# Filling the values' block diagonal tiles by DMA from one row tile

### What does this kernel compute?

```python
mixed = where(vm, x @ v_qkv, x @ l_qkv)              # vm: which expert a token goes to
q, k, v = split(mixed, 3)                            # 16 heads of 16
q, k = apply_rotary(q, k)
ctx = softmax(q k^T / 4, causal) @ v                 # per sequence and head
hidden = residual + where(vm, ctx @ v_dense, ctx @ l_dense)
cq = rms_norm(hidden) @ cq_w
ck, cv = split(encoder_outputs @ ckv_w, 2)           # 16 heads of 8
hidden = hidden + (softmax(cq ck^T / sqrt(8)) @ cv) @ cdense_w
hidden = hidden + expert_mlp(rms_norm(hidden))
```

### Which lines change?

The values of a pair are written once, rows as tokens, into one row tile (`v_row`, `cv_row`) whose columns of ones are set at the start, by one DVE and one ACT instruction over 128 rows. Four DMAs per tile then move the four 64-row halves into the block diagonal tiles. The value columns of the two weights are reordered on the host so that all first heads of the pairs of heads come before all second ones; the matmul reads its 34 or 18 columns as two pieces. Two semaphores of `shift` become one, and the initial memsets of ones are fewer.

```diff
+        v_row, cv_row = sb("v_row", 2 * HH * (HD + 1)), sb("cv_row", 2 * HH * (CHD + 1))
...
+        def values_of(ap, w):
+            return ap.rearrange("p (h d) -> p h d", d=w)
...
+            def move(dst, src, w, done):
+                half = HH * w
+                for b in range(2):
+                    for r in range(2):
+                        sp.dma_start(dst[b][64 * r:64 * r + 64, r * half:(r + 1) * half],
+                                     src[64 * b:64 * b + 64, r * half:(r + 1) * half]).then_inc(done, 16)
+            def move_v(j, p):
+                sp.wait_ge(v_evac, j + 1)
+                after(sp, pv_ready, 2 * (j - 1))
+                move(vbd[p], v_row, HD + 1, v_moved)
+            def move_cv(j, p):
+                sp.wait_ge(cv_copied, j + 1)
+                after(sp, pv2_ready, 2 * (j - 1))
+                move(vbd2[p], cv_row, CHD + 1, cv_moved)
...
             def body(do):
                 do(fetch, 0)
+                do(move_cv, 2)
                 do(store, 4)
+                do(move_v, 2)
...
                 act.wait_ge(ckv_ready, j + 1)
-                after(act, pv2_ready, 2 * (j - 1))
-                for b in range(2):
-                    for r in range(2):
-                        last = sc.activation(heads(vbd2[p][b][:, :], CHD + 1)[64 * r:64 * r + 64, :, r, 0:CHD],
-                                             heads(B[4][:, P:2 * P], CHD)[64 * b:64 * b + 64, :, r, :], ACT.Copy)
-                last.then_inc(cv_copied, 1)
+                after(act, cv_moved, 64 * j)
+                sc.activation(values_of(cv_row[:, :], CHD + 1)[:, :, 0:CHD], values_of(B[4][:, P:2 * P], CHD), ACT.Copy).then_inc(cv_copied, 1)
...
                 dve.wait_ge(lpart_done[2], j + 1)
-                lv = heads(l_part[:, 2 * D:3 * D], HD)
-                for b in range(2):
-                    rows = slice(64 * b, 64 * b + 64)
-                    for r in range(2):
-                        last = ve.scalar_tensor_tensor(heads(vbd[p][b][:, :], HD + 1)[64 * r:64 * r + 64, :, r, 0:HD],
-                                                       heads(B[1][:, 0:D], HD)[rows, :, r, :], scal[p][rows, 0:1],
-                                                       lv[rows, :, r, :], ALU.mult, ALU.add)
-                last.then_inc(v_evac, 1)
+                after(dve, v_moved, 64 * j)
+                ve.scalar_tensor_tensor(values_of(v_row[:, :], HD + 1)[:, :, 0:HD], values_of(B[1][:, 0:D], HD), scal[p][:, 0:1],
+                                        values_of(l_part[:, 2 * D:3 * D], HD), ALU.mult, ALU.add).then_inc(v_evac, 1)
...
-                                         values[b][:, m * w:(m + 1) * w], start=True, stop=True)
+                                         values[b][:, :].rearrange("p (s n d) -> p n s d", s=2, n=HH)[:, m, :, :], start=True, stop=True)
...
                     if h == 0:
-                        pe.wait_ge(v_evac, j + 1)
+                        pe.wait_ge(v_moved, 64 * j + 64)
...
                     pe.wait_ge(p2T_copied[h], j + 1)
+                    if h == 0:
+                        pe.wait_ge(cv_moved, 64 * j + 64)
```

More of the change, by code:

```diff
@@ L218, in build @@
         kexp_done = sem("kexp_done")
-        s_sc, mx_done, sub_done, p_done, pT_ready, pT_copied = (two(sem, n) for n in (
-            "scores_ready", "mx_done", "sub_done", "p_done", "pT_ready", "pT_copied"))
+        s_sc, sub_done, p_done, pT_ready, pT_copied = (two(sem, n) for n in (
+            "scores_ready", "sub_done", "p_done", "pT_ready", "pT_copied"))
         (h1T_ready, h1T_copied, cqT_ready, cqT_copied, kexp2_done, pv2_ready, rden2_done, catt_done,
@@ L225, in build @@
         s_passed = sem("score_operands_passed")
-        s_sc2, mx2_done, sub2_done, p2_done, p2T_ready, p2T_copied = (two(sem, n) for n in (
-            "scores2_ready", "mx2_done", "sub2_done", "p2_done", "p2T_ready", "p2T_copied"))
+        mx_done, mx2_done = sem("mx_done"), sem("mx2_done")
+        v_moved, cv_moved = sem("v_moved"), sem("cv_moved")
+        s_sc2, sub2_done, p2_done, p2T_ready, p2T_copied = (two(sem, n) for n in (
+            "scores2_ready", "sub2_done", "p2_done", "p2T_ready", "p2T_copied"))
         h2_stored, slot_stored = two(sem, "h2_stored"), two(sem, "slot_stored")
@@ L270, in tiles @@
             body(TILES - 1, 0)
-        def heads(ap, w):
-            return ap.rearrange("p (n r w) -> p n r w", r=2, w=w)
+        def values_of(ap, w):
+            return ap.rearrange("p (h d) -> p h d", d=w)
         def once(j):
@@ L359, in _ @@
                     n += 1
-            pool.wait_ge(s_init, n)
-            for bufs, w in ((vbd[0], HD), (vbd[1], HD), (vbd2[0], CHD), (vbd2[1], CHD)):
-                for t in bufs:
-                    for r in range(2):
-                        gp.memset(heads(t[:, :], w + 1)[64 * r:64 * r + 64, :, r, w:w + 1], 1.0).then_inc(s_init, 1)
-                        n += 1
+            for t in (v_row, cv_row):
+                gp.memset(t[:, :], 1.0).then_inc(s_init, 1)
+                n += 1
             pool.wait_ge(s_init, n)
@@ L541, in _ @@
             act.wait_ge(s_vec, 80)
-            act.wait_ge(s_init, 28)
+            act.wait_ge(s_init, 14)
             sc.activation(bias_w[:, :], hid[:, 0:D], ACT.Copy).then_inc(bias_split, 1)
@@ L791, in _ @@
             ve.tensor_tensor(bias_lo, bias_raw, bias_w[0:1, :].bitcast(F32), ALU.subtract).then_inc(bias_split, 1)
-            dve.wait_ge(s_init, 28)
+            dve.wait_ge(s_init, 14)
             def split_qkv(k):
@@ L856, in shift @@
                 ms = m[:, h * HH:(h + 1) * HH]
-                ve.tensor_reduce(ms, s3, AX.X, ALU.max).then_inc(m_done[h], 1)
-                dve.wait_ge(m_done[h], n)
+                ve.tensor_reduce(ms, s3, AX.X, ALU.max).then_inc(m_done, 1)
+                dve.wait_ge(m_done, 2 * n + h - 1)
                 ve.tensor_tensor(s3, s3, ms.unsqueeze(2).to_broadcast([P, HH, SEQ]), ALU.subtract).then_inc(done[h], 1)
@@ L1082, in _ @@
             product(B[2][:, 0:D], [(wmem[:, k * P:(k + 1) * P], wg2_raw[:, k * D:(k + 1) * D]) for k in range(KT)]).then_inc(s_pe_set, 1)
-            pe.wait_ge(s_init, 28)
+            pe.wait_ge(s_init, 14)
             def split3(dst, xhi, xlo, whi, wlo, width, k_tiles, col, wait_low, end=True):
@@ L1211, in step @@
                     if once(j):
-                        pe.wait_ge(s_init, 31)
+                        pe.wait_ge(s_init, 17)
                     pe.wait_ge(qT_copied, j + 1)
@@ L1444, with by_side @@
     experts = ("v", "l")
+    def by_side(w, d):
+        return w.reshape(-1, HH, 2, d).transpose(0, 2, 1, 3).reshape(w.shape[0], -1)
+    for e in experts:
+        w = v[f"{L1}{e}_qkv"]
+        v[f"{L1}{e}_qkv"] = np.concatenate([w[:, :2 * D], by_side(w[:, 2 * D:], HD)], 1)
+    w = v[L1 + "ckv_w"]
+    v[L1 + "ckv_w"] = np.concatenate([w[:, :DC], by_side(w[:, DC:], CHD)], 1)
     qkv = np.stack([k_tiles(v[f"{L1}{e}_qkv"]).reshape(P, KT, 3, D) for e in experts], 3)
```

### Where does the old version spend its time?

The page is one execution under the profiler, slowest core; times in us unless marked ns, Lnnn a source line. Parts: engine busy times, 40 slices in busy tenths (PEclk is TensorE's granted clock), DMA queues, the critical chain, the costliest instruction groups (busy, mean ns, idle before and its releaser), DMA issues.

```text
span 918.8 us, 23404 instructions
## 1 busy us (share of the span) xinstructions
PE 833.0 (91%) x7263; PEld 680.8 (74%) x7264; DVE 652.4 (71%) x1427; ACT 499.8 (54%) x1429; POOL 504.1 (55%) x1040
## 2 busy tenths in 40 slices
PE   4499999999999999999999999999759999999994
PEld 3367777767777777777677777777449999999994
DVE  3678888888888888888888888887524454444541
ACT  3356666666666666666666666665423343433431
POOL 2455456555556555565555565556235666666662
PEclk9989999999999999999999999999969999999998
DMA  6001111100011100001111011000001111111110
GB/s 213 23 25 30 31 30 32 57 29 29 29 29 46 41 29 29 29 30 57 29 29 29 29 51 36 29 29 6 13 24 36 35 40 34 40 40 34 40 40 17
DMA packets 29501, 33.91 MB, mean 37 GB/s; under 512 B 5440, under 2 KB 26882, under 8 KB 29474
## 3 DMA queue, kind: packets, MB, share of 16 engines
q1 hardware_dynamic: 25250, 25.01, 9.0%
q0 software_dynamic: 4224, 8.56, 3.0%
HBM read 25.14 MB, written 8.55 MB: 37 GB/s over the span
## 4 chain that ended last, share of the span: by engine, by line
PE 41%; DVE 40%; issue 9%; ACT 5%; DMA 2%; SPq 1%; POOL 0%; ACTq 0%; POOLq 0%; DVEq 0%
PE bank L1093 28%; PE bank L1100 9%; DVE mx L857 9%; DVE bank L859 5%; DVE vbd L931 4%; DVE rot L939 4%; DVE x L908 4%; PE bank L1243 4%; DVE p0n L889 3%; ACT p L581 3%; DVE l_att L963 2%; DVE qk L919 2%; DVE att L867 1%; DVE h L983 1%; ACT x1hi L563 1%
## 5 line engine op out<-in xcount | busy, mean ns | idle before, releaser
L441 POOL TENSOR_TENSOR rot<-qk,trig 128x256 f32<-128x256 f32 x64 | 58.7, 937 | 111.9 <-DVE qk L919 111.9
L859 DVE TENSOR_TENSOR bank<-bank,mx 128x512 f32<-128x512 f32 x128 | 89.5, 700 | 4.4
L857 DVE TENSOR_REDUCE mx<-bank 128x8 f32<-128x512 f32 x128 | 87.4, 683 | 3.4 <-PE bank L1291 2.4
L387 POOL TENSOR_TENSOR tick<-nhalf 1x1 f32<-1x1 f32 x261 | 54.2, 207 | 65.0 <-DVE probs L1043 41.8
L1100 PEld LDWEIGHTS bank<-cst,probs 128*128 128x128 f32 x512 | 58.8, 141 | 40.8 <-issue 22.7
L1093 PE MATMUL bank<-mlp_hi,dense_hi 128*128 x264 | 87.8, 335 | 1.4 <-DVE dense_lo L1037 1.1
L1093 PE MATMUL bank<-qkv_hi,x1hi 128*128 128x512 f32 x192 | 85.0, 443 | 0.0
L459 POOL TENSOR_TENSOR kexp<-ckT,cst 128x1024 f32<-128x1024 f32 x32 | 61.5, 1922 | 42.9 <-PE bank L1291 42.9
L1100 PE MATMUL bank<-cst,probs 128*128 128x128 f32 x512 | 80.9, 281 | 3.9 <-ACT probs L670 3.0
L1093 PE MATMUL bank<-mlp_lo,dense_hi 128*128 x264 | 84.4, 322 | 0.0
L395 POOL TENSOR_TENSOR rstd<-v,nhalf 128x1 f32<-128x1 f32 x129 | 72.9, 565 | 10.1
(11 more groups left out here) (220 smaller groups left out, 2497.8 us busy)
## 6 DMA issues: line engine op xcount, KB each, us to landing
xcT<-in_xcT SPq DMA_DIRECT2D x32, 192.0 KB, 2.4
mlp_raw<-in_mlp_w SPq DMA_DIRECT2D x32, 134.0 KB, 2.4
xin<-in_x SPq DMA_DIRECT2D x32, 128.0 KB
h_rows<-h SPq DMA_DIRECT2D x32, 128.0 KB, 1.7
cin<-in_ctx SPq DMA_DIRECT2D x32, 64.0 KB
mlp_lo<-in_qkv_w SPq DMA_DIRECT2D x2, 768.0 KB, 7.5
mlp_lo<-in_l_w SPq DMA_DIRECT2D x1, 640.0 KB, 4.5
kself<-h_rows,gi POOLq DMA_INDIRECT x33, 2.9
```

The source lines that it names most:

```text
L387: gp.tensor_tensor(tick[:, n:n + 1], nhalf[0:1, :], nhalf[0:1, :], ALU.add)
L441: gp.tensor_tensor(dst[:, :, lo:lo + HD // 2], src[:, :, hi:hi + HD // 2], trig[:, HD + lo:HD + lo + HD // 2].unsqueeze(1).to_broadcast([P ...
L857: ve.tensor_reduce(ms, s3, AX.X, ALU.max).then_inc(m_done[h], 1)
L859: ve.tensor_tensor(s3, s3, ms.unsqueeze(2).to_broadcast([P, HH, SEQ]), ALU.subtract).then_inc(done[h], 1)
```

### How fast was the old version?

| | |
|---|---|
| median of three runs | 920.72 us |
| the profiled execution's own time | 920.6 us |
| its span in the trace | 918.8 us |
| busy over the span | PE 833.0, PEld 680.8, DVE 652.4, ACT 499.8, POOL 504.1 us |
| busy in the stretch from 100 to 620 us (attention part) | PE 492.41, DVE 441.70, ACT 334.75, POOL 296.06 of 520 us |
| busy in the stretch from 700 to 900 us (MLP part) | PE 200.00, DVE 98.49, ACT 80.84 of 200 us |

### What was expected?

The prediction took a chain mostly through DVE's fixed order, with PE nearly full beside it, to bound each attention turn. About 0.7 us saved per turn, 22 us in all, gave 899 us, range 889 to 912.

### Did it help?

Change in run time: -0.2%.

The kernel after takes 919.0 us (median of 8 runs, 917.52 to 920.02) against 920.73 us before: a ratio of 0.998, with a 95% interval of 0.9971 to 0.9989. The change is 0.2% faster, 1.7 us; 22 us were forecast, and the time lies outside the range of 889 to 912 us.

What follows compares the result with a forecast made beforehand.

Steps and rivals of the forecast that it cites:

- Four instructions into one save 0.95 us of DVE per turn: Values' write into vbd: four DVE instructions, 1.43 us together, become one of 0.48 us; at most 30 us over 32 turns.
- ACT's shorter copies bring little: ACT's four instructions filling vbd are not among the chain's lines, so shortening them should bring little; no size given.
- The moves are hidden: Eight added DMA issues per turn, 0.33 us each on SyncE; four plus landing take under 4 us, values used a turn later.
- The chain of waits gives 24 us, two thirds of the write's 4%: DVE's vbd write holds 4% of the 918.8 us chain, 37 us; two thirds of that, 24 us, would go.
- PE waits for DVE 0.37 us before the first layer's scores and 0.43 us before the product with p0T: PE's waits behind the vbd write limit the gain to 0.8 us per turn, 26 us; about 0.7 taken, 22 us.

### Why was the prediction wrong?

The main cause: the time that the shorter write saved on DVE was lost a few instructions later, in the normalisation of the first layer's probabilities (p0n), because that instruction cannot finish before GpSimd's expansion of the cross keys does, and the expansion starts when PE has done with the tile that it overwrites. In each of the 27 turns from 100 to 620 us p0n ended 0.14 to 0.16 us behind the expansion, before the change and after it. In the stretch from 100 to 620 us the values' write fell from 37.6 to 12.9 us and p0n rose from 21.8 to 37.6 us. With the expansion put behind p0n, p0n took 0.29 us instead of 1.39 and the kernel 896.22 us instead of 919.0; the kernel before, changed in the same way, took 906.37 us instead of 920.7. So the write's saving was there, 10 us with the expansion out of the way against 1.7 us with it.

Even the 10 us are less than half of the 22 that were forecast. What holds the rest was not tested; in the shortened kernel with the expansion out of the way the chain that ended last spends 71% on PE, and in the turn looked at PE comes to p0n only 1.25 us after its end. Two other causes of the outcome were tried and set aside: without the moves the kernel still took 916.76 us, and with the MLP weights' load issued first in its turn, so that ACT no longer waited for it, 919.07 us.

Point by point:

- **Four instructions into one save 0.95 us of DVE per turn.** Right: four of 0.348 us became one of 0.479 us, 0.91 us less.
- **ACT's shorter copies bring little.** In keeping with the traces, not tested by itself: ACT is busy 24.5 us less over the span, and in the stretch from 100 to 620 us its waits for PE grew, ahead of its copy `x1hi` from 27.8 to 44.3 us and ahead of its copy `l_part` from 8.6 to 29.7 us.
- **The moves are hidden.** Right but for a small remainder: without them the kernel took 916.76 us, and over the whole span of the kernel after PE waited for a move once, for 0.2 us. The price of an issue was too low, though: the median issue of a move took 0.59 us of SyncE's queue and not 0.33, so four of them (2.4 us) and the landing (1.9 us) take some 4.3 us and not under 4.
- **The chain of waits gives 24 us, two thirds of the write's 4%.** Wrong. The chain says what ran last at each point, not what would run last if that were gone. Beside DVE's path from the write to p0n ran another that was just as long: PE's scores and projections, the cross scores, the expansion on GpSimd, the end of p0n. Since DVE's waiting for GpSimd lay inside p0n's duration, the chain of the kernel before called it work of DVE.
- **PE waits for DVE 0.37 us before the first layer's scores and 0.43 us before the product with p0T (p0n transposed), 0.8 us per turn to be had, of which 0.7 are taken, 22 us.** This is the step that failed: it lets what stands behind the write in DVE's order move up with it, and gives p0n no other wait than that order. A turn took 19.42 us before and 19.38 us after, 0.04 us less and not 0.7. The 0.37 us is idle time of the weight loading, not of the matmuls; it is there in the kernel after too (9.9 us in 27 turns, 10.1 before), with DVE no longer named as its releaser. The 0.43 us is a real gap, but it hangs on p0n, which still ended with the expansion. It stayed to the tenth: the waits of PE from 100 to 620 us, in the kernel before

```profile
PE bank L1152 <- DVE p0T L894: 10.6, 27, 0.4
```

and in the kernel after (us in total, times, longest):

```profile
PE bank L1165 <- DVE p0T L912: 10.6, 27, 0.4
```

PE's two other gaps behind DVE in that stretch, 10.2 us ahead of the transposition of `att` and 6.7 us ahead of that of `x`, were not counted in the prediction; they stayed too, at 10.1 and 6.7 us. With the expansion moved behind p0n the wait for p0T is gone from the list, in either kernel.

The sign was in the trace of the kernel before. p0n, 128 x 128 from SBUF, took 0.29 us in the first three turns, where no expansion runs beside it, and 0.81 us in the mean of the stretch, while the division of the cross attention, 128 x 128 from PSUM, took 0.29 us and a copy of that size 0.28 us. Half a microsecond of p0n was waiting, and its end stood right behind an instruction of GpSimd. The Trainium skill, "SBUF — State Buffer", section "Who interferes with whom", has the rule: a DVE instruction with two SBUF inputs contends with a GpSimd instruction that reads SBUF, the port pair that they share is an exclusive lock, and the order of issue decides which of the two blocks. The traces agree: p0n reads two SBUF tiles and starts behind the expansion, and it takes 1.39 us beside it, 0.29 us without it.

The same sign stands at a second place, which no run changed. `x`, the normalised output of the first layer, reads two SBUF tiles of 128 x 256 and runs beside GpSimd's expansion of the self keys (kself); one turn of the kernel before:

```profile
411.24 1.91 POOL L450 TENSOR_TENSOR kself<-kT,cst 128x1024 f32<-128x1024 f32 x1
...
412.31 1.12 DVE L908 SCALAR_TENSOR_TENSOR x<-fused,rstd,normw_bc 128x256 f32<-128x256 f32 x1
```

In the first two turns, with no expansion beside it, `x` took 0.48 us; in the stretch from 100 to 620 us it takes 1.19 us in the mean. In every turn of that stretch it ends 0.27 to 0.29 us behind the expansion, in the kernel before, in the kernel after and in all four variants that were run. What an order that parts these two would bring is not shown.

### What carries over to other kernels?

Before a saving is carried down an engine's order, look for instructions behind it that take longer than their shape does elsewhere in the same trace: their end may be tied to something else, and then a saving ahead of them only makes them longer, as p0n went from 0.81 to 1.39 us here. For DVE, compare an instruction with two SBUF inputs with what GpSimd runs at that moment; here the expansion was not urgent, and the one wait that starts it behind p0n was worth 22.8 us. An idle time before a weight load need not be idle time of the matmuls, and the chain of waits does not show a second path of nearly the same length.

### What did the runs show of the hardware?

- A blocked DVE instruction shows no wait. p0n's record is in the mean of a run 0.29, 0.81, 1.39 or 1.47 us long with the same work, its start is where DVE's order put it, and the row's idle time and the list of waits name no GpSimd.
- A DVE instruction that reads PSUM and one SBUF tile ran at its usual length beside the expansion: in the kernel before, the 128 x 256 addition that starts at 400.58 us takes 0.48 us, its mean in the stretch, with the expansion running from 400.54 to 402.45.
- A move of 34 KB from 64 rows of one SBUF tile to another landed 1.9 us after its issue (1.7 to 2.9), and SyncE's queue took 0.46 us or more for its issue, 0.59 in the median. 128 of these and 128 of 18 KB cost the kernel about 2 us of its time.
